# Recommender tower on one core: the first layer-2 products of a pair on VectorE take two chunks instead of four

## The chip, the cores and the metric

The kernel runs on one core of one Trainium2 chip. The metric is device microseconds of one execution of the program, the median of several runs. Engines are named as in the profile: PE is TensorE (its weight loads are PEld), DVE is VectorE, ACT is ScalarE, POOL is GpSimd, SP is SyncE, which here only issues DMAs.

## What is computed

512 samples, 32 embedding fields of 16 values each. A compressed interaction network of three layers with 64 outputs each, then a small dense tower. Cut to what matters:

```
e  = stack of 32 table lookups            # (512, 32, 16)
x0 = e; xk = e
for W in (W0, W1, W2):
    xk = relu(einsum('bmd,bhd,mhk->bkd', x0, xk, W))   # products of every field with every row of xk
    outs.append(sum(xk, axis=2))
h = concat(outs, dense_ctx); h = relu(h @ W_top1 + b); h = relu(h @ W_top2 + b); y = h @ W_top3
```

All data are fp32.

## The kernel before, in words

**Tiling.** The 512 x 16 columns are cut into eight *pairs* (NP = 8) of 1024 columns; a pair is two *tiles* of 512. For layers 1 and 2 the sum over (field, row) is cut into 16 *chunks* (NC = 16): chunk c is a copy of x0 shifted by c fields, 128 partitions x 1024 columns. A product chunk is x0's chunk times x1 (layer 1) or x2 (layer 2), and PE multiplies it by 128x64 weights into one PSUM bank, both tiles (`both`, line 614, two matmuls of 512 columns). A *group* is two chunks: eight groups a layer, and a group is printed as 8 matmul records.

**Who makes which product.** DVE makes the layer-0 products (line 531, two instructions a pair) and layer-1 products (line 545, eight a pair) into a ring of five slots. For layer 2 it multiplies in place: first the four chunks 12 to 15 in the tile `x0sh_shared` (line 555, two instructions of 4 chunks x 512 columns, one for each tile), then the pairs of chunks in `dve_chunks` (line 560). POOL multiplies chunks 2, 3, 8 and 9 (line 333), with the copy of x2 in SBUF. For the last pair `layer2` skips line 555, and for the pair before it the last two entries of `dve_chunks` are made later (`late_dve_chunks`, line 566).

**Order on each engine, for one pair p.** DVE: eight layer-1 products of p, two layer-0 products of p+1, line 555 twice, line 560 four times, and on to layer 1 of p+1. PE: layer 1 of p, layer 0 of p+1 (its last 16 small matmuls at line 664 wait for POOL's line 327), then layer 2 of p in the order 6, 7, 0, 1, 2, 3, 4, 5 of groups, so that chunks 12 to 15 come first. Between groups 6 and 7 PE does the transposes of pair p+2 (line 635), which wait for that pair's gathers. Some layer-2 and layer-1 groups of odd or even pairs have tower matmuls between them (lines 695 to 743). ACT, in its order: `layer1_done` copies x2 out of the layer-1 bank twice, once into PSUM for DVE (`x2_ps`, one semaphore count a tile) and once into SBUF for POOL (`x2_sb`), then reads the bank a third time for the sums (`keep_z`, line 383, semaphore `acc_read`); then `layer0_done` of p+1, then `copy_x0` of p+2 with two small stores to `x0_scratch`. SP: `load_shared(p+1)` when groups 6 and 7 have been used (`p2_used`), then, when the stores of p+2 have landed, `load_rep`, `load_far` and three `load_own` of p+2.

**Two waits ahead of layer 2 on PE.** `begin_unit` waits for `acc_read` of layer 1 of the same pair, because layer 2 uses the same PSUM bank; and each chunk waits for its product by `p2_dve_until` or `p2_pool_until`:

```
elif unit(p, layer) >= 2:
    pe.wait_ge(acc_read, unit(p, 1) + 1 if layer == 2 else unit(p, layer) - 1)
...
if c >= NC - LC and p < NP - 1:      # chunks 12 to 15: both halves of line 555
    return done + 2
```

Of the kernel before, what the change touches and what calls it, by code (L numbers as in the profile page):

```python
# [11 lines left out]
P = 128  # L12
# [3 lines left out]
TILE = 512  # L16
PAIR = 2 * TILE
BS = PAIR // D
NC = M * K // P
GC = 2  # L20
NG = NC // GC
LC = 4
# [22 lines left out]
def build(nc, fold, row_base, dense_t, ids, table, w0_fwd, w0_bwd, w1, w2, w_top1, b_top1, w_top2, b_top2, w_top3, eye, y):  # L45
    NP = ids.shape[1]
# [8 lines left out]
    with ExitStack() as ctx:  # L55
        def sb(name, shape, dt=F32):
            return ctx.enter_context(nc.sbuf_tensor(name, shape, dt))

        def psum(name, shape):
            return ctx.enter_context(nc.psum_tensor(name, shape, F32))  # L60
# [13 lines left out]
        x0sh_shared = sb("x0sh_shared", [P, LC, PAIR])  # L74
# [22 lines left out]
        x2_ps = psum("x2_ps", [P, PAIR])  # L97
# [59 lines left out]
        def x0_chunks(q, c, n):  # L157

            if c < NC - LC:
                return x0sh_own[q][:, c:c + n, :]  # L160
            return x0sh_shared[:, c - (NC - LC):c - (NC - LC) + n, :]
# [5 lines left out]
        def dve_chunks(p):  # L167

            if p == NP - 1:
                return ((12, 1), (13, 1), (14, 2), (0, 2), (4, 2), (6, 2), (10, 1))  # L170
            return ((0, 2), (4, 2), (6, 2), (10, 1 if p == NP - 2 else 2))

        def late_dve_chunks(p):

            return dve_chunks(p)[2:] if p == NP - 2 else ()

        def dve_steps(p):

            return len(dve_chunks(p)) + (0 if p == NP - 1 else 2)

        def p2_dve_until(p, c):

            done = sum(dve_steps(n) for n in range(p))
            if c >= NC - LC and p < NP - 1:
                return done + 2
            late = [n for n, (first, count) in enumerate(dve_chunks(p)) if first <= c < first + count]
            return done + dve_steps(p) - len(dve_chunks(p)) + late[0] + 1
# [181 lines left out]
        def _(act):  # L369
# [28 lines left out]
            def layer1_done(p):  # L398
                act.wait_ge(ring_used, layer1_turn(p, NG - 1) + 1)
                if p:  # L400
                    act.wait_ge(p2_dve, sum(dve_steps(n) for n in range(p)) - len(late_dve_chunks(p - 1)))
                for t in range(2):
                    spread_tile(bank(p, 1), x2_ps, t).then_inc(x2_ready, 1)
                if p:
                    act.wait_ge(p2_pool, sum(len(pool_chunks(n)) for n in range(p)))
                    act.wait_ge(p2_dve, sum(dve_steps(n) for n in range(p)))
                spread(bank(p, 1), x2_sb, x2_sb_ready)
                if p:
                    act.wait_ge(z_added[1], p)
                keep_z(bank(p, 1), 1)  # L410
# [102 lines left out]
        def _(dve):  # L513
# [34 lines left out]
            def layer2(p):  # L548
                for t in range(2):
                    dve.wait_ge(x2_ready, 2 * p + t + 1)  # L550
                    if p == NP - 1:
                        continue
                    half = x0sh_shared[:, :, TILE * t:TILE * t + TILE]
                    x2_half = x2_ps[:, TILE * t:TILE * t + TILE].unsqueeze(1).broadcast_to([P, LC, TILE])
                    nc.vector.tensor_tensor(half, half, x2_half, ALU.mult).then_inc(p2_dve, 1)  # L555
                for c, n in dve_chunks(p):
                    if (c, n) in late_dve_chunks(p):
                        continue
                    chunk = x0_chunks(p % 2, c, n)
                    nc.vector.tensor_tensor(chunk, chunk, x2_bc[n - 1], ALU.mult).then_inc(p2_dve, 1)  # L560

            def layer2_late(p):
                dve.wait_ge(x2_sb_ready, p + 1)
                for c, n in late_dve_chunks(p):
                    chunk = x0_chunks(p % 2, c, n)
                    nc.vector.tensor_tensor(chunk, chunk, x2_sb[:].unsqueeze(1).broadcast_to([P, n, PAIR]),
                                            ALU.mult).then_inc(p2_dve, 1)
# [30 lines left out]
            for p in range(NP):  # L598
                layer1(p)
                if p + 1 < NP:  # L600
                    layer0(p + 1)
                else:
                    layer2_late(p - 1)
                layer2(p)
# [5 lines left out]
        def _(pe):  # L610
# [66 lines left out]
            def layer2_group(p, n):  # L677
                g = L2_ORDER[n]
                for c in range(GC):
                    if GC * g + c in pool_chunks(p):  # L680
                        pe.wait_ge(p2_pool, p2_pool_until(p, GC * g + c))
                    else:
                        pe.wait_ge(p2_dve, p2_dve_until(p, GC * g + c))
                    done = both(bank(p, 2), w2_sb[:, GC * g + c, :], x0_chunks(p % 2, GC * g + c, 1)[:, 0, :],
                                n == 0 and c == 0, n == NG - 1 and c == GC - 1)
                if (n + 1) * GC % LC == 0:
                    done.then_inc(p2_used, 1)
# [171 lines left out]
```

## Time and profile before

| | us |
|---|---|
| median of 3 runs | 362.23 (362.2, 362.23, 365.03) |
| the profiled execution, its own time | 363.27 |
| its span (first to last instruction) | 360.9 |
| outside the span | 2.37 |
| mean granted TensorE clock | 0.972 of full |

Busy time says how long an engine had an instruction in it; the matmul ends are modelled. The profile also follows the work that ended last back through the waits (the chain); an instruction off that chain costs nothing by itself. In the timeline each line is: start in us, duration in us, engine, line, operation, output and inputs, count, and in brackets the idle time of the engine just before it with what ended it.

### The profile page before, as it was taken

The page shows a single profiled execution, that of the slowest core. Times are in us where ns is not written, and L with a number is a line of the kernel's source. Part 1 is how long each engine was busy: PE and PEld are TensorE (multiplying, and loading weights), DVE is VectorE, ACT ScalarE, POOL GpSimd, SP SyncE. Part 2 cuts the span into 40 slices and gives each one's busy share as a digit, 9 for nine tenths or more (in the row PEclk, how much of TensorE's full clock was granted, in tenths as well). Part 3 has the DMA queues.
Part 4 walks back from the last instruction along what each step waited for, and adds up shares of the span by engine and source line. Part 5 has one row for each costly group of instructions (what it writes and reads, how often), then busy time and mean ns, then how long its engine had stood idle before and what let it go on. Part 6 is the DMA issues. An engine that isn't in the chain of part 4 may idle for free.

```text
span 360.9 us, 4142 instructions
## 1 busy us (share of the span) xinstructions
PE 305.0 (85%) x1638; PEld 138.0 (38%) x1638; DVE 287.0 (80%) x141; ACT 89.1 (25%) x167; POOL 235.4 (65%) x236
## 2 busy tenths in 40 slices
PE   0029859399997999899989998999899989999990
PEld 0019523033333435344333353434343544432370
DVE  1000599399999999999979999999699999968800
ACT  1001021511108003701180019001620171014020
POOL 4757757897675977897759778977493029306600
PEclk9999969969999999999999999999999999999996
DMA  6407995967990897199507996779259865000000
GB/s 233 108 5 239 411 389 160 395 256 250 403 385 4 317 428 295 20 373 417 233 2 272 165 352 251 257 273 413 100 194 243 308 284 229 4 2 0 0 2 0
DMA packets 21413, 78.25 MB, mean 217 GB/s; under 512 B 10545, under 2 KB 15409, under 8 KB 17170
## 3 DMA queue, kind: packets, MB, share of 16 engines
q1 hardware_dynamic: 10322, 75.35, 55.9%
q10 hardware_dynamic: 6976, 1.58, 2.2%
q0 software_dynamic: 4096, 1.06, 2.0%
q8 instruction: 13, 0.21, 0.3%
q14 instruction: 6, 0.05, 0.0%
HBM read 76.39 MB, written 1.57 MB: 216 GB/s over the span
## 4 chain that ended last, share of the span: by engine, by line
PE 59%; DVE 15%; DMA 11%; issue 6%; POOL 4%; ACT 2%; SPq 1%; ACTq 0%; DVEq 0%
PE acc L614 48%; DMA x0sh_own<-x_scratch 8%; DVE x0sh_shared L555 5%; DVE ring L531 4%; POOL gath L303 4%; DVE ring L545 3%; PE x_ps L614 3%; PE aux L735 2%; DMA x_scratch<-x_t 2%; PE aux L635 1%; DVE x0sh_shared L560 1%; ACT x_ps L373 1%; PE aux L716 1%; PE aux L722 1%; DMA gath<-table,rows_sb 1%
## 5 line engine op out<-in xcount | busy, mean ns | idle before, releaser
L614 PE MATMUL acc<-ring,w_sb 128*64 128x512 f32 x640 | 147.6, 612 | 11.4 <-DVE ring L531 7.4
L303 POOL DMA_INDIRECT gath<-table,rows_sb x128 | 121.3, 948 | 43.4 <-issue 34.6
L333 POOL TENSOR_TENSOR x0sh_own<-x0sh_own,x_sb 128x1024 f32<-128x1024 f32 x34 | 79.5, 2374 | 41.8 <-ACT x_sb L373 41.8
L545 DVE TENSOR_TENSOR ring<-x0sh_own,x_ps 128x2048 f32<-128x2048 f32 x48 | 106.2, 2290 | 0.0
L614 PEld LDWEIGHTS acc<-ring,w_sb 128*64 128x64 f32 x640 | 54.0, 141 | 93.7 <-issue 70.4
L614 PE MATMUL acc<-x0sh_own,w_sb 128*64 128x512 f32 x336 | 74.7, 594 | 0.0
L560 DVE TENSOR_TENSOR x0sh_own<-x0sh_own,x_ps 128x2048 f32<-128x2048 f32 (+1 forms) x30 | 65.6, 2251 | 0.0
L531 DVE TENSOR_TENSOR ring<-x0sh_own,aux 128x2048 f32<-128x2048 f32 x16 | 36.0, 2289 | 35.2 <-DMA x0sh_own<-x_scratch 29.7
L373 ACT ACTIVATE x_ps<-acc 64x512 f32<-64x512 f32 x62 | 35.3, 570 | 78.7 <-PE acc L614 67.2
L614 PEld LDWEIGHTS acc<-x0sh_own,w_sb 128*64 128x64 f32 x336 | 25.5, 137 | 43.7 <-issue 41.5
L545 DVE TENSOR_TENSOR ring<-x0sh_shared,x_ps 128x2048 f32<-128x2048 f32 x16 | 36.0, 2291 | 0.4 <-PE acc L614 0.4
L555 DVE TENSOR_TENSOR x0sh_shared<-x0sh_shared,x_ps 128x2048 f32<-128x2048 f32 x14 | 31.4, 2287 | 6.0 <-ACT x_ps L373 6.0
L614 PE MATMUL acc<-x0sh_shared,w_sb 128*64 128x512 f32 x112 | 26.7, 596 | 8.0 <-DVE x0sh_shared L555 8.0
L311 POOL TENSOR_TENSOR relu_z<-relu_z 128x256 f32<-128x256 f32 (+1 forms) x42 | 25.1, 597 | 10.7 <-ACT relu_z L383 6.3
L635 PE MATMUL aux<-ident,gath 128*64 128x128 f32 x64 | 6.0, 312 | 25.3 <-DMA gath<-table,rows_sb 25.0
L383 ACT ACTIVATE relu_z<-acc 128x512 f32<-128x512 f32 x23 | 13.6, 597 | 53.2 <-PE acc L614 52.6
L373 ACT ACTIVATE x_sb<-acc 64x512 f32<-64x512 f32 x32 | 18.9, 591 | 0.5
L635 PEld LDWEIGHTS aux<-ident,gath 128*64 128x64 f32 x64 | 4.9, 158 | 29.9 <-issue 29.3
L621 PE MATMUL acc<-ident 128*128 128x128 f32 x110 | 15.0, 302 | 0.0
L614 PEld LDWEIGHTS acc<-x0sh_shared,w_sb 128*64 128x64 f32 x112 | 8.4, 136 | 17.1 <-ACT relu_z L383 9.3
L621 PEld LDWEIGHTS acc<-ident 128*128 128x128 f32 x110 | 14.5, 217 | 0.5 <-issue 0.5
L433 ACT ACTIVATE aux<-x0rep 128x512 f32<-128x512 f32 x16 | 9.0, 592 | 14.7 <-DMA x0rep<-x_scratch 14.5
(51 smaller groups left out, 117.2 us busy)
## 6 DMA issues: line engine op xcount, KB each, us to landing
x0sh_own<-x_scratch SPq DMA_DIRECT2D x23, 2048.0 KB, 15.7
x0sh_shared<-x_scratch SPq DMA_DIRECT2D x8, 2048.0 KB, 7.7
x0rep<-x_scratch SPq DMA_DIRECT2D x8, 512.0 KB, 7.6
gath<-table,rows_sb POOLq DMA_INDIRECT x128
x0sh_own<-x_scratch SPq DMA_DIRECT2D x2, 1024.0 KB, 7.9
w_sb<-w SPq DMA_DIRECT2D x2, 512.0 KB, 5.5
x_scratch<-x_t ACTq DMA_DIRECT2D x8, 128.0 KB, 2.0
x0far<-x_scratch SPq DMA_DIRECT2D x8, 128.0 KB, 8.2
```

The costliest lines, as they stand in the source:

```text
L303: pool.indirect_dma_start(out=gath[p % 2][:, D * jj:D * jj + D], out_offset=None, in_=table, in_offset=bass.IndirectOffsetOnAxis(ap=rows_s ...
L311: nc.gpsimd.tensor_tensor(out, a, b, ALU.add).then_inc(then, 1)
L333: nc.gpsimd.tensor_tensor(chunk, chunk, x2_sb[:], ALU.mult).then_inc(p2_pool, 1)
L373: last = nc.scalar.activation(x[64 * half:64 * half + 64, TILE * t:TILE * t + TILE], src[64 * t:64 * t + 64, :], ACT.Relu)
L383: nc.scalar.activation(relu_z[l][:], src[:], ACT.Relu).then_inc(acc_read, 1)
L531: nc.vector.tensor_tensor(ring[:, turn % RING, :, :], x0_chunks(q, GC * n, GC), aux[:].unsqueeze(1).broadcast_to([P, GC, PAIR]), ALU.mult) ...
L545: nc.vector.tensor_tensor(ring[:, turn % RING, :, :], x0_chunks(q, GC * g, GC), x1_bc, ALU.mult).then_inc(ring_ready, 1)
L555: nc.vector.tensor_tensor(half, half, x2_half, ALU.mult).then_inc(p2_dve, 1)
L560: nc.vector.tensor_tensor(chunk, chunk, x2_bc[n - 1], ALU.mult).then_inc(p2_dve, 1)
L614: last = nc.tensor.matmul(to[64 * t:64 * t + 64, :], w, prod[:, TILE * t:TILE * t + TILE], start=start, stop=stop)
L621: nc.tensor.matmul(to[:, 0:P], ident[:], ident[:], start=True, stop=True)
L635: last = nc.tensor.matmul(x0_ps[64 * t:64 * t + 64, P * jh:P * jh + P], gath[p % 2][:, P * jh + 64 * t:P * jh + 64 * t + 64], ident[:], st ...
```

## The change

The two instructions at line 555 take two chunks (12 and 13, 2 x 512 columns each) instead of four. Chunks 14 and 15 become an entry of their own at the head of `dve_chunks`, so one more instruction of line 560 follows, two chunks x 1024 columns. `p2_dve_until` lets chunks 12 and 13 wait for the two halves, and 14 and 15 for the new third step. The slice in `late_dve_chunks` moves by one so that the same two entries stay late. DVE has one instruction more a pair, in seven of the eight pairs; the elements multiplied are the same.

```diff
-            return ((0, 2), (4, 2), (6, 2), (10, 1 if p == NP - 2 else 2))
+            return ((14, 2), (0, 2), (4, 2), (6, 2), (10, 1 if p == NP - 2 else 2))
 
         def late_dve_chunks(p):
 
-            return dve_chunks(p)[2:] if p == NP - 2 else ()
+            return dve_chunks(p)[3:] if p == NP - 2 else ()
...
-            if c >= NC - LC and p < NP - 1:
+            if NC - LC <= c < NC - GC and p < NP - 1:
                 return done + 2
...
-                    half = x0sh_shared[:, :, TILE * t:TILE * t + TILE]
-                    x2_half = x2_ps[:, TILE * t:TILE * t + TILE].unsqueeze(1).broadcast_to([P, LC, TILE])
+                    half = x0sh_shared[:, 0:GC, TILE * t:TILE * t + TILE]
+                    x2_half = x2_ps[:, TILE * t:TILE * t + TILE].unsqueeze(1).broadcast_to([P, GC, TILE])
                     nc.vector.tensor_tensor(half, half, x2_half, ALU.mult).then_inc(p2_dve, 1)
```

## Rows read from the trace of the kernel before

**Rows 1.** The page: busy time and share of each engine; the chain by engine.
```profile
PE 305.0 (85%) x1638; PEld 138.0 (38%) x1638; DVE 287.0 (80%) x141; ACT 89.1 (25%) x167; POOL 235.4 (65%) x236
...
PE 59%; DVE 15%; DMA 11%; issue 6%; POOL 4%; ACT 2%; SPq 1%; ACTq 0%; DVEq 0%
```
**Rows 2.** The chain in order of time (start us, us, what), at pair 3.
```profile
182.61 1.25 DVE x0sh_shared L555
```
**Rows 3.** Groups by line and shape: busy us, mean ns, then idle before and releasers.
```profile
L555 DVE TENSOR_TENSOR x0sh_shared<-x0sh_shared,x_ps 128x2048 f32<-128x2048 f32 x14 | 31.4, 2287 | 6.0 <-ACT x_ps L373 6.0
L614 PE MATMUL acc<-x0sh_shared,w_sb 128*64 128x512 f32 x112 | 26.7, 596 | 8.0 <-DVE x0sh_shared L555 8.0
...
L560 DVE TENSOR_TENSOR x0sh_shared<-x0sh_shared,x_ps 128x1024 f32<-128x1024 f32 x2 | 2.4, 1218 | 4.2 <-ACT x_ps L373 4.2
```
**Rows 4.** Timeline of pair 2, from the readout of layer 1 to layer 2.
```profile
142.66 2.33 ACT L373 ACTIVATE x_ps<-acc 64x512 f32<-64x512 f32 x4 [5.46 <-PE acc L614]
...
144.35 4.50 DVE L555 TENSOR_TENSOR x0sh_shared<-x0sh_shared,x_ps 128x2048 f32<-128x2048 f32 x2
...
146.89 1.09 PE L664 MATMUL acc<-x0far,w_sb 128*64 128x128 f32 x16 [0.45 <-POOL x0far L327]
147.44 0.60 ACT L383 ACTIVATE relu_z<-acc 128x512 f32<-128x512 f32 x1
...
149.00 1.94 PE L614 MATMUL acc<-x0sh_shared,w_sb 128*64 128x512 f32 x8 [1.01 <-DVE x0sh_shared L555]
```
**Rows 5.** Timeline, the same place in pairs 3 and 4, with pair 4's transposes.
```profile
186.21 0.60 ACT L383 ACTIVATE relu_z<-acc 128x512 f32<-128x512 f32 x1
...
187.25 1.94 PE L614 MATMUL acc<-x0sh_shared,w_sb 128*64 128x512 f32 x8 [1.55 <-DVE x0sh_shared L555]
...
221.35 0.60 ACT L383 ACTIVATE relu_z<-acc 128x512 f32<-128x512 f32 x1
...
222.52 1.94 PE L614 MATMUL acc<-x0sh_shared,w_sb 128*64 128x512 f32 x8 [0.62 <-DVE x0sh_shared L555]
...
224.71 0.66 PE L635 MATMUL aux<-ident,gath 128*64 128x128 f32 x8 [0.25 <-issue]
```
**Rows 6.** Timeline, the same place in pair 6.
```profile
291.77 4.49 DVE L555 TENSOR_TENSOR x0sh_shared<-x0sh_shared,x_ps 128x2048 f32<-128x2048 f32 x2
...
295.31 0.60 ACT L383 ACTIVATE relu_z<-acc 128x512 f32<-128x512 f32 x1
...
296.40 3.65 PE L614 MATMUL acc<-x0sh_shared,w_sb 128*64 128x512 f32 x16 [1.62 <-DVE x0sh_shared L555]
...
299.86 1.92 PE L614 MATMUL acc<-x0sh_own,w_sb 128*64 128x512 f32 x8
```
**Rows 7.** Timeline of DVE in pair 7: two one-chunk products, then one of two chunks.
```profile
325.82 4.55 DVE L560 TENSOR_TENSOR x0sh_shared<-x0sh_shared,x_ps 128x1024 f32<-128x1024 f32 x3 [4.25 <-ACT x_ps L373]
```
**Rows 8.** Timeline: POOL's last sum of layer 2 and PE's fold behind it, in pair 4.
```profile
208.85 0.32 POOL L311 TENSOR_TENSOR z<-relu_z 128x64 f32<-128x64 f32 x1
...
209.24 0.31 PE L701 MATMUL aux<-z,fold_sb 128*64 128x128 f32 x1
```
**Rows 9.** Timeline of the DMA issues around layer 2 of pairs 3 and 4.
```profile
190.47 0.53 ACTq L428 DMA_DIRECT2D x_scratch<-x_t  x1
...
191.37 0.51 SPq L241 DMA_DIRECT2D x0sh_shared<-x_scratch  x1
...
192.37 0.51 SPq L231 DMA_DIRECT2D x0rep<-x_scratch  x1
...
226.21 1.52 ACTq L428 DMA_DIRECT2D x_scratch<-x_t  x1
...
227.11 0.51 SPq L241 DMA_DIRECT2D x0sh_shared<-x_scratch  x1
...
234.95 0.51 SPq L231 DMA_DIRECT2D x0rep<-x_scratch  x1
```
**Rows 10.** The chain in order of time: pair 5's first own load, and DVE behind it.
```profile
194.80 18.61 DMA x0sh_own<-x_scratch
...
213.49 0.06 DVE ring L531
```

## Prediction

> **What bounds the kernel now.** I read the page's busy times first, then the chain in order of time, the groups by line and shape, and last the timeline around the first layer-2 matmul of each pair.
>
> The busy shares name no single bound: PE 85%, DVE 80%, POOL 65%, and the chain is 59% PE and 15% DVE [rows 1]. The chain changes hands. It runs along DVE up to the second half of line 555 of pair 2, which ends at 144.35 + 4.50 = 148.85; from the first layer-2 matmul at 149.00 it is PE, without a pause, through layer 2 of pair 2 and layer 1 of pair 3, and ACT's x2 then lets DVE start line 555 of pair 3 at 182.61 [rows 2, 4]. The same alternation comes again with the first layer-2 matmul of pair 4 (222.52) and of pair 6 (296.40) [rows 5, 6]. So what the end of the program sees of the change is how much earlier PE starts layer 2 in pairs 2, 4 and 6. Pairs 3 and 5 matter only through what they pass on; in pairs 0 and 1 something else (DVE's unbroken work, POOL's) sets what comes next.
>
> PE's idle time in front of these matmuls is 8.0 us in 6 waits, all put down to line 555 [rows 3]: that is the most the change can reach, and the reader should not take it for the gain.
>
> **The change part by part.**
>
> *One more DVE instruction.* A product of 2048 elements takes 2.287 us, one of 1024 takes 1.218 [rows 3]; but they overlap. Two of 1024 and one of 2048 took 4.55 us in pair 7 [rows 7]; less 2.28 for the last, the two small ones occupy 2.27. Two of line 555 together take 4.50, so they follow each other by 4.50 - 2.29 = 2.21 [rows 3, 4]. Where before four chunks took 2 x 2.21 = 4.42, now it is 2.27 + 2.21 = 4.48: DVE pays about 0.07 us a pair, 0.5 over seven pairs. I cost it at nothing, because DVE is not what PE will wait for in pairs 2, 4 and 6 (next step); without that cover the price is 0.14 at pair 2, where two pairs have gone before. The other bound is two durations against one, 2 x 1.218 - 2.287 = 0.15 a pair; pair 7's row is the very sequence, so I take 0.07.
>
> *The products are ready earlier.* Chunks 12 and 13 are ready 2.27 after line 555 starts, plus about 0.14 from DVE's end to PE's start (148.85 to 149.00). For pair 2: 144.35 + 0.14 + 2.27 + 0.14 = 146.9, against 149.0 now [rows 4]. That is 2.1 us, more than any wait it removes.
>
> *What is late next.* PE's own earlier work ends at 147.98 in pair 2 (line 664, itself held 0.45 by POOL) [rows 4]. But `begin_unit` also waits for `acc_read`, ACT's third reading of the layer-1 bank, and that is line 383, after both copies of x2: from 142.66 to 148.04 in pair 2 [rows 4]. Nothing in the change moves this reading. So layer 2 can start at 148.04 + about 0.1 (ACT's end to PE, which no row here shows; bounds nothing and the 0.14 of DVE) = 148.15. The gain is **0.85** at pair 2, not 1.0 and not 2.1.
>
> Behind it: a group takes PE 1.73 (296.40 to 299.86 holds two [rows 6]), so even without the transposes in between it asks for chunks 14 and 15 at 149.9; DVE has them at 144.49 + 2.27 + 2.29 + 0.14 = 149.2. Then it asks for chunks 0 and 1 at 151.6, ready 2.21 after the others at 151.4. No new wait. Queued behind PE's wait on the third step are the rest of layer 2 and the `p2_used` count that SP waits for.
>
> *Pair 3* starts layer 2 at 186.81 + 0.1 = 186.92 in place of 187.25, 0.33 earlier [rows 5]. It doesn't arrive: PE's fold of the z sums (line 701, 209.24) comes 0.07 after POOL's last sum at 209.17 [rows 8], and POOL's sums follow its own gathers, so PE would wait there instead. Passed on: 0.03.
>
> *Pair 4.* The readout ends at 221.95, so PE starts at 222.06, 0.46 before 222.52 [rows 5]. But the transposes behind group 6 already waited 0.25 and ran at 224.71 [rows 5], for gathers that share the DMA engines with pair 5's loads. If the gathers land as now, nothing is gained (bound 0); if they stop mattering, 0.46 + 0.25 = 0.7. The loads ahead of them start 0.33 earlier, with pair 3's layer 2, so I take **0.35**.
>
> *Pair 5* gains 0.33 as pair 3 does, and here no POOL wait stands behind it; layer 1 of pair 6 ends that much sooner. *Pair 6:* the readout, at 295.91 now, ends at 295.58, and PE starts at 295.69 instead of 296.40: **0.71** [rows 6]. There are no transposes here, so DVE is tighter: chunks 14 and 15 at 291.84 + 2.27 + 2.29 + 0.14 = 296.5, asked for at 297.4; chunks 0 and 1 at 298.7, asked for at 299.1. It holds by 0.4 (without the 0.33 carried from pair 5 this term is 0.38, its lower bound).
>
> *The tail* behind pair 7's x2 is moved as a whole.
>
> **Sum.** 0.85 + 0.35 + 0.71 = 1.9 us. The profiled execution is 363.27 with a span of 360.9 and 2.37 around it: 359.0 + 2.37 = 361.4. It lay 1.04 above the median of 362.23, so the median should be 362.23 - 1.9 = **360.3**. Own range: the terms' lower bounds 0.8 + 0 + 0.4 = 1.2, upper 0.95 + 0.7 + 0.8 = 2.45, so 359.8 to 361.0.
>
> **The rivals.**
>
> *B: the whole wait comes back.* If ACT's reading were not the second bound, PE would start when its own work ends and the products allow: 1.0 at pair 2, 0.62 + 0.25 at pair 4, and at pair 6 1.16, where chunks 0 and 1 (298.7 against 299.86) stop it. Sum 3.0, time 359.2. For it: the trace's rows name line 555, not ACT, as the last releaser. Against: ACT's end at 148.04 leaves only 0.96 to any start.
>
> *C: nothing reaches the end.* PE's earlier start is spent waiting for the next thing: the gathers at the transposes in pairs 2 and 4, and POOL at the folds. Pair 6 alone leaves 0.4 to 0.7, and DVE's 0.14 may come back: 361.9, between 361.5 and 362.5. For it: the 0.07 at line 701, the 0.25 at the transposes [rows 5, 8]. Against: pair 2's transposes follow group 6 without a wait now, though no row says by how much they could come earlier.
>
> *D: slower, through a load that overtakes a store.* SP issues the shared load when group 7 has been used, and ACT issues pair 5's small stores after work that doesn't move. In pair 3 the second store is issued from 190.47 to 191.00 and the load at 191.37 [rows 9]; with PE 0.33 earlier the load goes out at 191.04, just behind. In pair 4 a store whose issue took 1.52, past the load at 227.11, left the next load waiting until 234.95, 7.84 after the shared load, where pair 3 shows 1.00 (192.37 less 191.37): 6.8 us late [rows 9]. Pair 5's own load landed at 194.80 + 18.61 = 213.41, and DVE wanted it at 213.49 [rows 10]: no slack there. DVE in turn is 1.6 ahead of the readout at pair 4 (213.49 + 4.42 + 0.07 + 2.27 + 0.14 = 220.4 against 221.95). It decides when the load leaves before the store's issue has ended. At most it costs 6.8 - 1.6 = 5.2 (365.5); as the DMA queue has idle time to catch up in, half, 2.6: 362.9.
>
 By that rule D costs nearly nothing and the time is 360.3; the 6.8 us of pair 4 speak against leaning on it, and no other row here shows the case.
>
> **How the numbers follow.** The forecast (A) 0.62, B 0.07, C 0.18, D 0.13. A measurement of this kernel tells about 1% (3.6 us) from no change. A, B, C and the lower half of D all lie within it; only several of B's bounds at once pass 358.6 (0.03), only D with stalls in both odd pairs passes 365.9 (0.04). The range from 359.3 to 362.7 holds A, C and the lower part of D, with 0.15 to 0.2 left out, most of it above.
>
> **What would show it.** Right: PE's first layer-2 matmul starts about 0.1 us after ACT's line 383 ends, in pairs 1 to 6, and its wait is put down to ACT or vanishes from line 555's account; DVE's period grows by 0.07 a pair; line 701 of pair 4 waits for POOL by some 0.3; pair 2 and pair 6 give most. Wrong: layer-2 matmuls that start ahead of line 383's end (B); transposes or folds that wait as long as PE gained (C); a line 531 of DVE that waits on a load, with the shared load issued inside the store's issue (D); two small products that take well over 2.27.

## The result and the profile after

The changed kernel takes 361.68 us (median of 20 runs, 359.75 to 365.04), the kernel before 363.97 in its 20 runs beside them: a ratio of 0.9945 with an interval of 0.9921 to 0.9968, which is 2.0 us less (1.2 to 2.9). The forecast was 1.9 less. Its absolute time, 360.3, is 1.4 below the measured one; it started from 362.23, the median of three runs. The size of the gain came out; how it is made up did not come out in every term, and that is what the experiments are about.

The changed kernel's page (busy time of the engines, the chain by engine), then its groups by line and shape:

```profile
PE 304.3 (85%) x1638; PEld 131.4 (37%) x1638; DVE 287.6 (80%) x148; ACT 88.9 (25%) x167; POOL 235.9 (66%) x236
...
PE 50%; DVE 16%; DMA 11%; POOL 8%; issue 7%; ACT 4%; SPq 1%; ACTq 0%; DVEq 0%; POOLq 0%
```
```profile
L614 PE MATMUL acc<-x0sh_shared,w_sb 128*64 128x512 f32 x112 | 26.6, 598 | 3.1 <-ACT relu_z L383 3.0
...
L555 DVE TENSOR_TENSOR x0sh_shared<-x0sh_shared,x_ps 128x1024 f32<-128x1024 f32 x14 | 16.5, 1215 | 4.5 <-ACT x_ps L373 4.5
```

DVE has seven instructions more, 148 for 141, and 0.6 us more work. What matters is the wait in front of the first layer-2 matmuls: it was 8.0 us, put down to DVE's line 555 [rows 3]; it is 3.1, and 3.0 of that is put down to ACT's line 383. The wait has not gone, it has a new owner, the readout that frees the PSUM bank. ACT's share of the chain goes from 2% [rows 1] to 4%.

One handover shows it closely. This is the timeline of the changed kernel at pair 2, the place of [rows 4], and under it the chain in order of time there:

```profile
142.90 2.33 ACT L373 ACTIVATE x_ps<-acc 64x512 f32<-64x512 f32 x4 [5.46 <-PE acc L614]
145.16 2.34 DVE L555 TENSOR_TENSOR x0sh_shared<-x0sh_shared,x_ps 128x1024 f32<-128x1024 f32 x2
...
147.15 1.09 PE L664 MATMUL acc<-x0far,w_sb 128*64 128x128 f32 x16
147.43 2.28 DVE L560 TENSOR_TENSOR x0sh_shared<-x0sh_shared,x_ps 128x2048 f32<-128x2048 f32 x1
147.68 0.60 ACT L383 ACTIVATE relu_z<-acc 128x512 f32<-128x512 f32 x1
...
148.33 1.94 PE L614 MATMUL acc<-x0sh_shared,w_sb 128*64 128x512 f32 x8
```
```profile
147.68 0.61 ACT relu_z L383
148.28 0.04 issue
148.33 1.94 PE acc L614 x8
```

The two small products are done 2.34 after 145.16, at 147.50; PE starts only at 148.33, 0.05 after ACT's readout has ended at 148.28. PE's own work, line 664, ends at 147.15 + 1.09 = 148.24, so in this pair the readout is last by 0.04 only, and PE does not stand idle, as it does not in pair 4; in pairs 1, 3, 5 and 6 it waits for the readout, 3.0 us in all. Seen from ACT's first copy of x2 the start moves from 149.00 - 142.66 = 6.34 to 148.33 - 142.90 = 5.43, so 0.91 is gained on the spot. The next places, pairs 3, 4 and 6 (corresponding to [rows 5, 6, 8]):

```profile
185.54 0.60 ACT L383 ACTIVATE relu_z<-acc 128x512 f32<-128x512 f32 x1
...
186.19 1.94 PE L614 MATMUL acc<-x0sh_shared,w_sb 128*64 128x512 f32 x8 [1.17 <-ACT relu_z L383]
...
208.60 0.32 PE L701 MATMUL aux<-z,fold_sb 128*64 128x128 f32 x1 [0.25 <-POOL z L311]
...
213.50 4.49 DVE L531 TENSOR_TENSOR ring<-x0sh_own,aux 128x2048 f32<-128x2048 f32 x2 [0.59 <-issue]
...
220.73 0.60 ACT L383 ACTIVATE relu_z<-acc 128x512 f32<-128x512 f32 x1
...
221.38 1.94 PE L614 MATMUL acc<-x0sh_shared,w_sb 128*64 128x512 f32 x8
...
224.89 0.66 PE L635 MATMUL aux<-ident,gath 128*64 128x128 f32 x8 [1.57 <-issue]
...
295.11 0.60 ACT L383 ACTIVATE relu_z<-acc 128x512 f32<-128x512 f32 x1
...
295.76 3.65 PE L614 MATMUL acc<-x0sh_shared,w_sb 128*64 128x512 f32 x16 [0.43 <-ACT relu_z L383]
```

PE starts 0.05 after line 383 ends every time. In pair 4 it starts early, and then its transposes wait 1.57 for gathers, where before they waited 0.25. DVE's line 531 now waits 0.59 for pair 5's own load, where before there was no wait.

To follow what arrives, I count every time from DVE's first layer-0 product of pair 1 behind its startup wait (69.64 before, 70.30 after), and take the difference of the two kernels; so pair 2 is (149.00 - 69.64) - (148.33 - 70.30) = 1.33. The third column is a second profile of the changed kernel, on another chip; the last compares two kernels of the experiments below, in which the early stores of `y` are out of the way in both.

| gain so far, us | forecast | after | changed, second profile | both with `y` late |
|---|---|---|---|---|
| PE's layer 2 starts, pair 2 | 0.85 | 1.33 | 0.95 | 1.34 |
| DVE's line 555, pair 3 | 0.85 | 1.33 | 0.95 | 1.33 |
| PE's layer 2 starts, pair 4 | 1.34 | 1.80 | 1.42 | 1.72 |
| PE's transposes, pair 4 | 1.20 | 0.48 | 1.84 | 1.70 |
| PE's layer 2 starts, pair 6 | 1.91 | 1.30 | 2.71 | 2.55 |
| DVE's last layer-2 products, pair 7 | 1.91 | 1.30 | 2.72 | 2.56 |

The profiled execution of after lost 1.3 at one place, between PE's start in pair 4 and the transposes behind it; the other two columns lose next to nothing there.

### The profile page after: what moved, and what is told of

It reads as the page before. It is cut to its first block, busy times and chain, and to the rows that moved or that the text cites. A ratio compares the mean times of both kernels' runs of the same rounds, so it can differ in the third digit from the quotient of the medians.

```text
span 359.6 us, 4149 instructions
## 1 busy us (share of the span) xinstructions
PE 304.3 (85%) x1638; PEld 131.4 (37%) x1638; DVE 287.6 (80%) x148; ACT 88.9 (25%) x167; POOL 235.9 (66%) x236
## 3 DMA queue, kind: packets, MB, share of 16 engines
HBM read 76.39 MB, written 1.57 MB: 217 GB/s over the span
## 4 chain that ended last, share of the span: by engine, by line
PE 50%; DVE 16%; DMA 11%; POOL 8%; issue 7%; ACT 4%; SPq 1%; ACTq 0%; DVEq 0%; POOLq 0%
PE acc L614 40%; DMA x0sh_own<-x_scratch 8%; POOL gath L303 7%; DVE ring L545 7%; DVE ring L531 4%; PE x_ps L614 3%; DVE x0sh_own L560 3%; PE aux L735 2%; DVE x0sh_shared L560 2%; DMA x_scratch<-x_t 2%; ACT x_sb L373 2%; PE aux L635 1%; ACT relu_z L383 1%; PE aux L716 1%; ACT x_ps L373 1%
## 5 line engine op out<-in xcount | busy, mean ns | idle before, releaser
L614 PEld LDWEIGHTS acc<-ring,w_sb 128*64 128x64 f32 x640 | 50.2, 138 | 100.6 <-issue 76.8
L614 PEld LDWEIGHTS acc<-x0sh_own,w_sb 128*64 128x64 f32 x336 | 24.0, 137 | 45.2 <-issue 42.3
L383 ACT ACTIVATE relu_z<-acc 128x512 f32<-128x512 f32 x23 | 13.6, 597 | 52.8 <-PE acc L614 52.2
L560 DVE TENSOR_TENSOR x0sh_shared<-x0sh_shared,x_ps 128x2048 f32<-128x2048 f32 (+1 forms) x10 | 20.5, 2067 | 2.9 <-ACT x_ps L373 2.9
L555 DVE TENSOR_TENSOR x0sh_shared<-x0sh_shared,x_ps 128x1024 f32<-128x1024 f32 x14 | 16.5, 1215 | 4.5 <-ACT x_ps L373 4.5
```

The lines of the kernel that those rows point to most:

```text
L383: nc.scalar.activation(relu_z[l][:], src[:], ACT.Relu).then_inc(acc_read, 1)
L614: last = nc.tensor.matmul(to[64 * t:64 * t + 64, :], w, prod[:, TILE * t:TILE * t + TILE], start=start, stop=stop)
```

## The experiments

All were timed in five rounds, beside the kernel before on the same chip. Line numbers move by up to seven where an edit adds lines.

**The changed kernel once more**, unedited, on another chip.

> The changed kernel once more, as the reference for the next three on one chip. Theory: about 2.0 us (0.55%) under the kernel before; PE's first layer-2 matmul 5.43 us after ACT's first x2 copy in every pair from 1 to 6; the transposes of pair 4 wait 1 to 2 us and line 531 of pair 4 some 0.5 us. Rival (the gain is spread over more than the three handovers): over 3 us under it.

358.71 against 360.81: 0.9937 (0.9911 to 0.9964). Pair 4 in its trace, DVE's first layer-0 product and PE:

```profile
211.00 4.47 DVE L531 TENSOR_TENSOR ring<-x0sh_own,aux 128x2048 f32<-128x2048 f32 x2
...
219.55 1.94 PE L614 MATMUL acc<-x0sh_shared,w_sb 128*64 128x512 f32 x8
221.32 0.61 PE L635 MATMUL aux<-ident,gath 128*64 128x128 f32 x8
```

The gain is 2.1 us by the medians, as before within the intervals, and the handovers lie where they lay (5.43 after ACT's first copy). The waits expected in pair 4 did not come: none of line 531, none of the transposes. The gathers that the transposes need land 3.3 to 11.4 us after their issue here, and 6.1 to 14.0 in after; there the last is issued at 218.72 and PE goes on at 224.89. So the 0.59 and 1.57 of after belong to that execution's loads and gathers, not to the change as such.

**The split alone.** PE waits for all four chunks again, so that only DVE's smaller instructions are left of the change.

```diff
-            if NC - LC <= c < NC - GC and p < NP - 1:
-                return done + 2
+            if c >= NC - LC and p < NP - 1:
+                return done + 3
```

> The changed kernel's three DVE instructions, but PE waits for the third before any of chunks 12 to 15, as it did for both halves before. Theory (the gain is the earlier wait, and one more instruction costs 0.07 us a pair that is seen only while PE waits for DVE): PE's first layer-2 matmul stands 4.7 us behind line 555's start in place of 4.65, time as the kernel before, 0 to 0.4 us more. Rival (smaller products help by themselves, by shared memory or PSUM traffic): about 2 us less than before.

363.7 against 363.16: 1.0028 (1.0007 to 1.0048), 1.0 us slower, a little more than expected. Pair 2:

```profile
143.37 2.34 DVE L555 TENSOR_TENSOR x0sh_shared<-x0sh_shared,x_ps 128x1024 f32<-128x1024 f32 x2
...
146.18 0.60 ACT L383 ACTIVATE relu_z<-acc 128x512 f32<-128x512 f32 x1
...
148.05 1.94 PE L614 MATMUL acc<-x0sh_shared,w_sb 128*64 128x512 f32 x8 [1.74 <-DVE x0sh_shared L560]
```

PE starts 4.68 after line 555 does (before: 149.00 - 144.35 = 4.65) and waits 1.74 for DVE again, although ACT's readout ended at 146.78. The smaller instructions by themselves bring nothing; the gain is all in what PE waits for.

**ACT's readout moved forward.** If the readout is the new bound, taking it ahead of the SBUF copies of x2 must let PE start earlier still. The copies then read `relu_z`, so POOL gets x2 later; the last sum of `z` waits for them.

```diff
-                spread(bank(p, 1), x2_sb, x2_sb_ready)
                 if p:
                     act.wait_ge(z_added[1], p)
                 keep_z(bank(p, 1), 1)
+                act.wait_ge(acc_read, unit(p, 1) + 1)
+                spread(relu_z[1], x2_sb, x2_sb_ready)
...
+            dve.wait_ge(x2_sb_ready, NP)
             sum_z(NP - 1, 1, 1)
```

> The changed kernel, with ACT reading the layer-1 bank out for the sums before it makes x2 for POOL (which it then makes from that readout), so that the bank is free 2.4 us sooner and POOL's x2 comes 0.6 later. Theory (ACT's readout is the wait that took over): PE's first layer-2 matmul no longer stands 5.43 us behind ACT's first x2 copy; in pairs 3 and 5 it comes about 1.2 us sooner, when PE's layer 0 ends; in pair 2 only 0.3, held by POOL. The time moves little, between 0.5 us less and 1 us more than the changed kernel, as POOL's chain is 0.6 later. Rival (products or PE's own work decide): the 5.43 stays.

364.14, 1.0072 (1.0043 to 1.01): 5.4 us slower than the changed kernel on the same chip. The time was missed. The timeline of pair 3, with DVE's next layer-0 products in pairs 4 and 6 below:

```profile
179.70 2.33 ACT L373 ACTIVATE x_ps<-acc 64x512 f32<-64x512 f32 x4 [8.68 <-PE acc L616]
...
182.06 0.60 ACT L383 ACTIVATE relu_z<-acc 128x512 f32<-128x512 f32 x1
...
183.79 1.89 PE L616 MATMUL acc<-x0sh_shared,w_sb 128*64 128x512 f32 x8
...
187.88 0.51 SPq L241 DMA_DIRECT2D x0sh_shared<-x_scratch  x1
188.50 0.37 ACTq L427 DMA_DIRECT2D x_scratch<-x_t  x1
188.90 0.53 ACTq L429 DMA_DIRECT2D x_scratch<-x_t  x1
...
200.90 0.51 SPq L231 DMA_DIRECT2D x0rep<-x_scratch  x1
...
212.49 4.49 DVE L532 TENSOR_TENSOR ring<-x0sh_own,aux 128x2048 f32<-128x2048 f32 x2 [0.64 <-issue]
...
289.02 4.49 DVE L532 TENSOR_TENSOR ring<-x0sh_own,aux 128x2048 f32<-128x2048 f32 x2 [2.95 <-issue]
```

The mechanism is confirmed where it was to be seen: in pair 3 PE starts 4.09 after ACT's first copy in place of 5.43. In pairs 1 and 2 it is 5.05 and 5.16; there PE's own work is what is left, and it comes to layer 2 without standing idle. But PE, being faster, frees `x0sh_shared` sooner, SP sends the 2 MB shared load at 187.88, and ACT's two stores of pair 5's x0 leave behind it. The first lands with the load, the second 4.8 us after it, and SP, which waits for both, issues `x0rep` 13 us after the load. This is the collision of rival D, made by an experiment instead of by the change.

**The stores put behind the load**, and nothing else: PE does the transposes one group later, so that ACT's stores follow them.

```diff
-                    if n == 1 and p + 2 < NP:
+                    if n == 2 and p + 2 < NP:
```

> The changed kernel, with the transposes one group later (after group 7), so that the x0 stores go out behind the shared load in every pair. Theory of the prediction's rival D: the stores land with the shared load, the next load (x0rep) leaves 6 to 8 us after the shared load in every pair instead of 1.4, and in pair 4 line 531 waits for pair 5's load: 2 to 5 us more than the changed kernel. Rival (queues take turns packet by packet): stores land in about 2 us, x0rep leaves some 3 us after the shared load, and pair 4's transposes lose their wait: 0 to 1.5 us less.

363.4, 1.0073 (1.0045 to 1.0101): 4.7 us slower than the changed kernel. DMA issues of pair 3 and the waits of DVE, then the DMA issues of that stretch by kind, with their size and the median us to landing:

```profile
189.54 0.51 SPq L241 DMA_DIRECT2D x0sh_shared<-x_scratch  x1
190.40 0.37 ACTq L426 DMA_DIRECT2D x_scratch<-x_t  x1
190.80 0.53 ACTq L428 DMA_DIRECT2D x_scratch<-x_t  x1
...
204.60 0.51 SPq L231 DMA_DIRECT2D x0rep<-x_scratch  x1
...
216.13 4.49 DVE L531 TENSOR_TENSOR ring<-x0sh_own,aux 128x2048 f32<-128x2048 f32 x2 [3.57 <-issue]
```
```profile
x_scratch<-x_t ACTq DMA_DIRECT2D x1, 128.0 KB, 7.0
...
x_scratch<-x_t ACTq DMA_DIRECT2D x1, 64.0 KB, 13.8
```

Ahead of the load the same two stores land in 2.0 and 1.9 us. In pair 3, issued 0.86 us behind it, they take 7.0 and 13.8, and the loads that follow come 15.1 us after the shared load in place of about 1.4. The first store lands with the load (7.9). The second lands much later, and that is not the shared load's doing alone: in pairs 3 and 5 a store of `y` is issued on the same queue behind it. In pair 4, where none is, both stores land with the load (7.7), and `x0rep` follows it by 8.6:

```profile
x_scratch<-x_t ACTq DMA_DIRECT2D x1, 128.0 KB, 7.1
...
x_scratch<-x_t ACTq DMA_DIRECT2D x1, 64.0 KB, 7.3
```

The 4.7 us lie within the 2.6 to 5.2 at which rival D was priced, but not by its working: D had one stall of 6.8 us with 1.6 of slack, and here the loads are late in both odd pairs, and DVE waits 3.57 and 2.57 for them.

By the Trainium skill, "DMA: Bandwidth & Descriptors", section "Queues, rings and completion order", each DMA engine goes round the queues that have work, and drains a whole packet of one before it turns to the next. The trace does not contradict this: it counts 144 packets for the load and 800 for the two stores, so stores that take turns with the load can still be in work when the load is done. What I had drawn from the rule, that D would cost nearly nothing, does not follow from it, and the measurement decides against it.

In the changed kernel the collision did not come. In the profile of after the second store of pair 3 is issued from 189.81 to 190.34, the load at 190.32. It leaves 0.02 before the store's issue has ended, where before it left 0.37 behind [rows 9]; the stores land in 2.0 and 1.9, and `x0rep` follows 1.38 later instead of 1.00. The prediction let D decide as soon as the load leaves before that end, and this is too early: with the early readout and `y` late (below), pair 4's load leaves 0.49 before it, and both stores still land in 2.0. `x0rep` came late (7.84 and 8.23 after the load) in pair 4 of before and after, where the load left 0.62 and 0.73 before it, and in the runs where the load left ahead of the whole of the store's issue.

**The loads held back until the stores have landed.** SP waits for the stores of p+2 first; once with the early readout, once with the changed kernel alone.

```diff
+                if p + 2 < NP:
+                    wait_stored(p + 2)
                 load_shared(p + 1)
                 if p + 2 < NP:
-                    wait_stored(p + 2)
                     load_rep(p + 2)
```

> The early readout of e2_release_early, and SP waits for the x0 stores to land before it issues the shared load (the wait it has anyway, one place earlier). Theory (the stores behind the shared load are what made e2 slow): stores land in 2 us, x0rep leaves within 1 us of the shared load, lines 531 have no wait; 4 to 6 us less than e2, within -0.5 and +1 us of the changed kernel. Rival (POOL 0.6 later): as e2, within 1 us.

> The changed kernel with only SP's wait for the x0 stores moved ahead of the shared load. Theory (in the changed kernel the store's issue ends just as the load's begins, so the order is kept mostly, and lost in pair 4 of one profile): as the changed kernel or up to 0.7 us less, x0rep within 1 us of the shared load in all pairs. Rival (the shared load, some 2 us later, is late for layer 1): line 545 waits for it before chunk 12, 1 to 2 us a pair more.

With the early readout 369.77, 1.0198 (1.0177 to 1.0219); with the changed kernel alone 365.27, 1.007 (1.0047 to 1.0093). Both were missed: I had taken this order for a cure or harmless. In the second, the shared load of pair 3 goes out at 191.01, 1.36 after the stores' issue has ended, and

```profile
213.50 4.49 DVE L532 TENSOR_TENSOR ring<-x0sh_own,aux 128x2048 f32<-128x2048 f32 x2 [1.27 <-issue]
...
224.84 0.66 PE L636 MATMUL aux<-ident,gath 128*64 128x128 f32 x8 [2.25 <-issue]
...
290.56 4.49 DVE L532 TENSOR_TENSOR ring<-x0sh_own,aux 128x2048 f32<-128x2048 f32 x2 [1.15 <-issue]
```

Seen from PE's layer 2 of pair 3 the shared load leaves 1.37 later than in after, and it lands 15.0 us after its issue instead of 7.6. The loads of the odd pairs have no slack for that: it comes back as waits of DVE and, through the gathers, of PE. How much of it is the delay itself and how much the store of `y`, which the next test is about, is not separated here.

**The early stores of `y` taken away.** What makes these loads so late? In the stretch 186 to 222 us a 512-byte store of `y` (128 rows of 4 bytes) is issued right after the first own load. Here the two early stores of `y` are issued in pair 7; first with the changed kernel.

```diff
-                act.dma_start(y[i * P:i * P + P, :], y_sb[:, i:i + 1]).then_inc(y_out, 16)
+                if i >= NB - 2:
+                    store_y(i)
...
+                    if p == NP - 1:
+                        for n in range(NB - 2):
+                            store_y(n)
```

> The changed kernel, with the first two small stores of y issued in pair 7, when the loads are through, in place of pairs 3 and 5. Theory (these 4-byte stores hold up the loads, and the loads hold up the gathers that pair 4's transposes wait for): pair 5's loads land some 8 us sooner, line 531 of pair 4 has no wait, the transposes follow group 6 without the 1.57 us; 1.5 us less than the changed kernel (1 to 2). Rival (the loads take that long by their bytes): transposes and line 531 wait as before, same time.

358.38, 0.9942 (0.9916 to 0.9968), the same as the changed kernel on that chip, so the time was missed: there the loads already came in time. The loads themselves did change. First the changed kernel, then this one: what the DMA engines moved (GB/s) in 40 slices of 0.9 us from 186 to 222, and the own loads with their median us to landing.

```profile
GB/s 0 0 48 171 291 291 437 400 382 492 269 375 513 93 76 18 36 94 109 91 309 401 370 463 429 334 481 369 444 391 390 462 387 371 427 189 28 0 0 18
...
x0sh_own<-x_scratch SPq DMA_DIRECT2D x3, 2048.0 KB, 18.3
```
```profile
GB/s 0 0 168 323 109 473 309 510 364 382 410 466 476 396 437 420 372 513 335 480 387 352 483 354 426 439 364 464 135 23 25 9 9 1 9 9 0 0 18 0
...
x0sh_own<-x_scratch SPq DMA_DIRECT2D x3, 2048.0 KB, 13.6
```

With the store of `y` there is a stretch of seven slices under 110 GB/s, 6.3 us; without it there is none while the loads run, and the loads land 4.7 us sooner.

> The early readout of e2_release_early together with the late y stores. Theory (in e2 the shared load left ahead of the x0 stores, and the stall was that plus the y stores in pairs 3 and 5): x0rep still leaves 8 to 10 us after the shared load, but not 13 to 15; line 532's waits for loads (0.64 in pair 4, 2.95 in pair 6) go to 0; 2 to 4 us less than e2. Rival (e2 is slow because POOL's x2 comes 0.6 later): as e2, within 0.5 us.

With the early readout as well: 361.35, 0.9959 (0.9939 to 0.998). Against the kernel before on each chip, the changed kernel with the early readout is 0.7% slower with the stores of `y` in place and 0.4% faster without them. The stores of x0 still land late (the second of pair 3 after 9.4 us in place of 12.0, `x0rep` 10.4 us after the shared load), yet DVE does not wait. So most of the loss of the early readout comes where both delays meet. Not all of it: the changed kernel with `y` late, without the early readout, has 0.9942 above and 0.9905 below.

The trace shows where the 1.34 goes. It is seen in pairs 3 and 5 alone; in pairs 1, 2, 4 and 6 PE starts 5.04 to 5.16 after ACT's first copy, again without standing idle. And PE's folds of the z sums (line 701, here 710) in pairs 2 and 4 wait longer for POOL, 1.91 and 2.25 in place of 0.98 and 0.25 in after:

```profile
135.10 0.32 PE L710 MATMUL aux<-z,fold_sb 128*64 128x128 f32 x1 [1.91 <-POOL z L311]
```

So a part of that test's rival is in it, POOL's later x2: POOL's layer-2 products of pair 1 start 5.61 after ACT's first copy, and 4.84 with `y` late alone. That this is what makes the folds wait was not tested by itself.

> The kernel before with the first two y stores issued in pair 7. Theory (without the change the loads of pair 5 just land in time, so the y stores cost it little): 0 to 0.5 us less than before, and pair 4's transposes without their wait. Rival (the y stores cost the kernel their 8 us of transfer in part): 1 us or more less.

> The changed kernel with the y stores late once more, beside e3_y_late_before on one chip: together with the kernels before and changed, four cases. Theory (what the profile of the changed kernel lost at pair 4 was the loads and gathers behind the y stores): the change is worth 2.3 to 2.8 us here, a little more than with the y stores in place. Rival: the change is worth no more than 2.0 us here.

Both were on one chip with the kernel before at 362.47. Before with `y` late: 362.58, 0.9999 (0.9976 to 1.0021), no gain. Changed with `y` late: 359.8, 0.9905 (0.9869 to 0.9941). So on this chip, with the late loads out of the way, the change is worth 362.58 - 359.8 = 2.8 us, in the traces 2.56 (the table's last column), and of all versions tried this has the lowest ratio. The same kernel had 0.9942 on the other chip, 2.1 us by the ratio, so that the change gains more without the early stores is shown on one chip only. Neither trace shows a wait of the transposes in pair 4.

**The readout made later by one instruction.** ACT reads the bank once more into a spare tile, just ahead of line 383: first in the changed kernel, then in the kernel before.

```diff
+                nc.scalar.activation(extra[:], bank(p, 1)[0:64, :], ACT.Relu)
                 if p:
                     act.wait_ge(z_added[1], p)
                 keep_z(bank(p, 1), 1)
```

> The changed kernel with one more ACT instruction (64x512, 0.59 us, into a scratch tile that nothing reads) between the copy of x2 for POOL and line 383's readout. Theory (the readout is the wait that took over): PE's first layer-2 matmul stands 6.0 us behind ACT's first x2 copy in place of 5.43 in all of pairs 1 to 6, and 1 to 2 us more than the changed kernel. Rival (PE's start is decided by its own work or the products): start and time unchanged.

> The kernel before with the same extra ACT instruction. Theory (line 555 still ends later than the readout there): start at line 555's end plus 0.14 as before in pairs 1 and 2; in pairs 3 to 6 the readout passes line 555 by 0.1 to 0.2; 0 to 0.5 us more than before. Rival (the extra instruction costs by itself, wherever it stands): as much more as e11 against the changed kernel.

Changed with it: 364.91, 1.0058 (1.0023 to 1.0093). Pair 2:

```profile
146.11 0.59 ACT L409 ACTIVATE extra<-acc 64x512 f32<-64x512 f32 x1
146.61 0.58 ACT L384 ACTIVATE relu_z<-acc 128x512 f32<-128x512 f32 x1
...
147.24 1.94 PE L616 MATMUL acc<-x0sh_shared,w_sb 128*64 128x512 f32 x8 [0.62 <-ACT relu_z L384]
```

PE starts 0.05 after the readout, now 5.90 after the first copy: the extra instruction delays PE by 0.47, all of it. In the kernel before with the same edit PE's start in pair 2 stays with DVE:

```profile
148.07 1.94 PE L616 MATMUL acc<-x0sh_shared,w_sb 128*64 128x512 f32 x8 [1.60 <-DVE x0sh_shared L557]
...
213.80 4.49 DVE L533 TENSOR_TENSOR ring<-x0sh_own,aux 128x2048 f32<-128x2048 f32 x2 [1.25 <-issue]
...
289.31 4.49 DVE L533 TENSOR_TENSOR ring<-x0sh_own,aux 128x2048 f32<-128x2048 f32 x2 [1.71 <-issue]
```

At the handover that is the difference the theory asked for. The times did not follow. Before with it takes 367.26, 1.0121 (1.0082 to 1.016), 4.4 us more by the ratio, where next to nothing was expected; the changed kernel with it is 4.1 us above the changed kernel by the ratios (1.0058 and 0.9945), where 1 to 2 were. That both lose as much is what the rival said, that the extra instruction costs by itself. The trace puts 1.25 + 1.71 = 2.96 of that on DVE's waits for the own loads of pairs 5 and 7; the changed kernel with the edit waits 2.66 and 2.40 there. So the pair shows the bound at the handover in its traces and not in its times, as the edit disturbs the loads as well as the readout. Why an instruction of 0.5 us on ACT does that isn't settled: in the kernel before with the edit, pair 5's own load is issued 19.75 after DVE's layer-0 products of pair 3 start, as before (19.68), and lands later all the same.

## Why the prediction was right, and where it was not

- **The bound that comes next** was right, and the traces show it from both sides: ACT moved forward moves PE by 1.34 in pairs 3 and 5 (5.43 to 4.09), ACT made later moves PE by 0.47 in pair 2. In pairs 2, 4 and 6, on which the sum rests, the readout is last by little: moved forward, with `y` late, it gives 0.27 to 0.37, and then PE's own work decides. Rival B (the whole wait comes back) falls: no layer-2 matmul starts ahead of line 383's end. From ACT's end to PE it is 0.05, where I took 0.1.
- **DVE's price** was right: its period from pair 1 to pair 2 is 145.16 - 109.93 = 35.23 against 35.15 before, 0.08 for the forecast 0.07, and hidden.
- **Pair 2, forecast 0.85**: the local part was right (0.91), the term too small. The sentence that failed is that in pairs 0 and 1 "something else" sets what comes next. It held nearly in the second profile (0.95), but in after ACT's first copy at pair 2 came 73.02 - 72.60 = 0.42 sooner, handed on from pair 1, where PE's layer 2 started 1.40 sooner (0.96 in the second profile), and the term was 1.33.
- **Pair 3** passed on next to nothing, as forecast: PE waits 0.25 for POOL at line 701 (about 0.3 forecast).
- **Pair 4, forecast 0.35 between 0 and 0.7**, is the step that failed. It left its bounds on both sides: in after the term is 0.48 - 1.33 = -0.85, in the second profile 1.84 - 0.95 = 0.89, and with `y` late 1.70 - 1.34 = 0.36. I had bounded it by "the gathers land as now", and they need not: in after they land 6.1 to 14.0 us after their issue, in the second profile 3.3 to 11.4. They share the DMA engines with pair 5's loads, which the store of `y` holds up; that this is what makes the gathers late was argued, and no test separates it. The low stretch of the GB/s row was 5.4 us before, 6.3 in the second profile and 8.1 in after (six, seven and nine slices under 170), and DVE's wait at line 531 was 0, 0 and 0.59. PE's wait at the transposes was 0.25, 0 and 1.57, so it does not follow the stretch alone.
- **Pair 6, forecast 0.71**: 1.30 - 0.48 = 0.82 in after, 2.71 - 1.84 = 0.87 in the second profile, 2.55 - 1.70 = 0.85 with `y` late. Mis-sized by 0.11 to 0.16, of which 0.05 is the step from ACT's end to PE.
- **Rival C** (nothing arrives) happened in part, at the transposes, in one profile. **Rival D** did not decide. That a load ahead of the stores makes the next load late was right; the condition was not, as the load did leave before the store's issue had ended, by 0.02, and nothing came of it.

So the total of 1.9 was hit partly by luck, as errors of either sign offset each other: 1.33 - 0.85 + 0.82 = 1.3 in the profile of after, 2.6 to 2.7 in the traces where the loads come in time, 2.0 over the runs.

## What to carry to other kernels

When a wait names one engine, list every wait of the same instruction and cost the second-latest: it, and not the length of the named wait, gives the gain. An engine that gets faster also frees its buffers earlier, so look at which large load this sends off, and which small store that load may overtake. Where a load lands just in time, a term behind it has no floor at zero.

## What the hardware did that I had not expected

- Stores of 128 and 64 KB issued 0.86 us behind a 2 MB load on another queue land 7.1 and 7.3 us after their issue, with the load, instead of 2.0 and 1.9. Where a store of `y` follows them on their queue it is 7.0 and 13.8.
- A store of 512 bytes in rows of 4 bytes holds up 2 MB loads on another queue: own loads land in 18.3 us with it and 13.6 without (the median of three). The stretch under 170 GB/s lasted 5.4 us in before and 10.8 with the extra instruction in the changed kernel (twelve slices). How long it lasts varies from one profile to the next, and why stays open.
- The second x0 store of pair 4 takes 1.62 us to issue in after, 1.52 before [rows 9], and 0.53 in the second profile and with `y` late. With the loads held back until the stores have landed it takes 1.51, so the shared load is not what lengthens it; the cause stays open.
